# Attention scores from two row tiles of 64 rows, keys in a block diagonal half as wide

### What is the reference?

```python
qkv = (x @ qkv_w + qkv_b).reshape(B, N, 3, num_heads, Dh).transpose(2, 0, 3, 1, 4)
q, k, v = (qkv[0] * scale, qkv[1], qkv[2])
...
S_A = q @ jnp.swapaxes(k_m, -1, -2)
S_C = q_m @ jnp.swapaxes(k, -1, -2)
S_B = q_m @ jnp.swapaxes(k_m, -1, -2)
maxC = S_C.max(axis=-1, keepdims=True)
expA = jnp.exp(S_A - S_A.max(axis=-1, keepdims=True))
expC = jnp.exp(S_C - maxC)
...
pinv = moore_penrose_iter_pinv(expB, pinv_iters)
prod = expA @ (pinv @ (expC @ v_aug))
```

### What does the change do?

The queries and keys of 4 heads now lie on each half of the 128 rows in a first arrangement, f = 0: heads 0 to 3 on rows 0 to 63, heads 6 to 9 on rows 64 to 127. In the second, f = 1, the other 2 heads of each six lie on the first 32 rows of each half, and on the other 32 rows are columns that a mask of zeros removes. The block diagonal is 4 x 65 columns for f = 0 and 2 x 65 for f = 1, on all 128 rows. The scores of an image are four matmuls with 64 rows each: the upper half of the rows writes the first bank, the lower half the second. To place the columns, the weights of queries and keys come by four transfers of 96 x 4 pieces of 256 bytes and those of the values by two more, where there were two transfers with whole rows; the biases come by four transfers of 4-byte values after a memset on VectorE, where there was one. The projections of queries and keys have 128 stationary columns where they had 96. The memsets of rows 96 to 128 go.

```diff
@@ -98,10 +98,10 @@
 
         tokw = sb("tokw", [128, KT, D])
         tokb = sb("tokb", [128, D])
-        wqkv_h = sb("wqkv_h", [DA, 3 * D])
-        wqkv_l = sb("wqkv_l", [DA, 3 * D])
-        qkb = sb("qkb", [CH, 4])
-        qbs = sb("qbs", [CH, 2])
+        wqkv_h = sb("wqkv_h", [DA, 512 + D])
+        wqkv_l = sb("wqkv_l", [DA, 512 + D])
+        qkb = sb("qkb", [128, 4])
+        qbs = sb("qbs", [128, 2])
         vb = sb("vb", [128, D])
         wp_h = sb("wp_h", [DA, D])
         wp_l = sb("wp_l", [DA, D])
@@ -111,7 +111,8 @@
         bgb = sb("bgb", [128, E])
         ident = sb("ident", [128, 128])
         root = sb("root", [1, 128])
-        mask = sb("mask", [CH, HH])
+        mask = sb("mask", [128, 8])
+        quad = sb("quad", [128, 4])
 
         hid = sb("hid", [128, TILES, D])
         mv = sb("mv", [128, TILES, 2])
@@ -125,10 +126,12 @@
         xT_l = sb("xT_l", [DA, 2, N])
 
         qT = [front.take(4 * N).rearrange("p (f m n) -> p f m n", f=2, m=2) for s in range(2)]
-        kT = [front.take(4 * N)[0:CH].rearrange("p (f m n) -> p f m n", f=2, m=2) for s in range(2)]
+        kT = [front.take(4 * N).rearrange("p (f m n) -> p f m n", f=2, m=2) for s in range(2)]
 
         spare = sb("spare", [128, 4 * HH * N])
-        kbd = [t.rearrange("p (f m h n) -> p f m h n", f=2, m=2, h=HH) for t in (front.take(4 * HH * N), spare[:, :])]
+        kbd = [[t[:, 0:8 * N].rearrange("p (m h n) -> p m h n", m=2, h=4),
+                t[:, 8 * N:12 * N].rearrange("p (m h n) -> p m h n", m=2, h=2)]
+               for t in (front.take(12 * N), spare[:, 0:12 * N])]
         rmax = sb("rmax", [N, 2, H])
         sdiff = [front.take(H * N)[0:N].rearrange("p (h n) -> p h n", h=H) for m in range(2)]
         xexp = [front.take(H * N)[0:N].rearrange("p (h n) -> p h n", h=H) for m in range(2)]
@@ -395,8 +398,12 @@
             sp.dma_start(tokw[:, :, :], tok_w).then_inc(w_in, 16)
             patches(0)
             patches(1)
-            sp.dma_start(wqkv_h[:, :], qkv_w[0:DA, :]).then_inc(qkv_in, 16)
-            sp.dma_start(wqkv_l[:, :], qkv_w[DA:D, :]).then_inc(qkv_in, 16)
+            for dst, rows in ((wqkv_h, slice(0, DA)), (wqkv_l, slice(DA, D))):
+                for f in range(2):
+                    sp.dma_start(dst[:, 256 * f:256 * f + 256].rearrange("p (c n) -> p c n", c=4),
+                                 qkv_w[rows, NPATCH * f:NPATCH * f + 4 * CH].rearrange("p (c n) -> p c n", c=4)[
+                                     :, :, 0:NPATCH]).then_inc(qkv_in, 16)
+                sp.dma_start(dst[:, 512:512 + D], qkv_w[rows, 2 * D:3 * D]).then_inc(qkv_in, 16)
             for t in range(2, PAIRS):
                 patches(t)
             for dst, src in ((wp_h[:, :], proj_w[0:DA, :]), (wp_l[:, :], proj_w[DA:D, :]),
@@ -486,10 +493,8 @@
             pool.tensor_copy(iota_f[:, :], iota_i[:, :]).then_inc(eidx_ok, 1)
 
             pool.wait_ge(eidx_ok, 11)
-            for s in range(2):
-                pool.memset(qT[s][CH:ROWS], 0.0).then_inc(rows_zero, 1)
-                pool.memset(kbd[s][CH:ROWS], 0.0).then_inc(rows_zero, 1)
-            pool.wait_ge(rows_zero, 4)
+            pool.wait_ge(mask_ok, 3)
+            pool.tensor_tensor(quad[:, :], mask[:, 0:4], mask[:, 4:8], ALU.add).then_inc(mask_ok, 1)
             for m in range(2):
                 pool.tensor_tensor(head_row[:, m, :], ident[:, 32 * m:32 * m + HH],
                                    ident[:, 64 + 32 * m:64 + 32 * m + HH], ALU.add).then_inc(masks_ok, 1)
@@ -500,13 +505,13 @@
 
 
                 pool.wait_ge(k_ok, 2 * i + 2)
-                for f in range(2):
+                for f, h in ((0, 4), (1, 2)):
                     pool.tensor_tensor(
-                        kbd[s][0:CH, f], kT[s][:, f].unsqueeze(2).broadcast_to([CH, 2, HH, N]),
-                        mask[:, :].unsqueeze(1).unsqueeze(3).broadcast_to([CH, 2, HH, N]), ALU.mult,
+                        kbd[s][f], kT[s][:, f].unsqueeze(2).broadcast_to([128, 2, h, N]),
+                        quad[:, 0:h].unsqueeze(1).unsqueeze(3).broadcast_to([128, 2, h, N]), ALU.mult,
                     ).then_inc(kbd_ok, 1)
 
-            pool.wait_ge(mask_ok, 3)
+            pool.wait_ge(mask_ok, 4)
             spread_k(0, 0)
             spread_k(1, 1)
             pool.wait_ge(emb_done, PAIRS)
@@ -646,8 +651,13 @@
 
             act.dma_start(tokb[:, :], tok_b.partition_broadcast(128)).then_inc(tokb_in, 16)
             act.dma_start(hid[0:B, PAIRS, :], cls_tok[0, 0:1, :].partition_broadcast(B)).then_inc(cls_in, 16)
-            act.dma_start(qkb[:, :], qk_b).then_inc(qkv_in, 16)
             act.dma_start(vb[:, :], v_b.partition_broadcast(128)).then_inc(vb_in, 16)
+            act.wait_ge(qkb_zero, 1)
+            with nc.allow_non_contiguous_dma("two bias values a row, 192 rows in all"):
+                for f, n in ((0, NPATCH), (1, CH - NPATCH)):
+                    for u in range(2):
+                        act.dma_start(qkb[NPATCH * u:NPATCH * u + n, f:f + 3:2],
+                                      qk_b[NPATCH * f:NPATCH * f + n, u:u + 3:2]).then_inc(qkv_in, 16)
 
             def deviation1(n, cols):
 
@@ -678,9 +688,9 @@
                     act.wait_ge(score_done, 2 * i - 2)
                     act.wait_ge(kbd_ok, 2 * i - 2)
                 for f in range(2):
-                    act.activation(qT[s][0:CH, f].rearrange("p m n -> p (m n)"), bank[1][0:CH, 130 * f:130 * f + 130],
+                    act.activation(qT[s][:, f].rearrange("p m n -> p (m n)"), bank[1][:, 130 * f:130 * f + 130],
                                    ACT.Identity, bias=qbs[:, f:f + 1], scale=DH ** -0.5).then_inc(q_ok, 1)
-                for f, src in ((0, bank[1][0:CH, 260:390]), (1, bank[0][0:CH, 256:386])):
+                for f, src in ((0, bank[1][:, 260:390]), (1, bank[0][:, 256:386])):
                     act.activation(kT[s][:, f].rearrange("p m n -> p (m n)"), src,
                                    ACT.Identity, bias=qkb[:, 2 + f:3 + f], scale=1.0).then_inc(k_ok, 1)
 
@@ -1403,8 +1413,9 @@
                     pe.wait_ge(k_ok, 2 * i)
                 xh, xl = (x[:, :, :].rearrange("p m n -> p (m n)") for x in (xT_h, xT_l))
                 for f in range(4):
-                    dst = bank[1][0:CH, 130 * f:130 * f + 130] if f < 3 else bank[0][0:CH, 256:386]
-                    last = two(dst, wqkv_h[:, CH * f:CH * f + CH], wqkv_l[:, CH * f:CH * f + CH], xh, xl)
+                    dst = bank[1][:, 130 * f:130 * f + 130] if f < 3 else bank[0][:, 256:386]
+                    cols = slice(256 * (f % 2) + 128 * (f // 2), 256 * (f % 2) + 128 * (f // 2) + 128)
+                    last = two(dst, wqkv_h[:, cols], wqkv_l[:, cols], xh, xl)
                 last.then_inc(qk_done, 1)
 
             def project_v(i, m):
@@ -1423,9 +1434,10 @@
                 if not isinstance(i, int) or i:
                     pe.wait_ge(g_ok, 2 * i + m - 1)
                     pe.wait_ge(w_ok, 2 * i + m - 1)
-                for f in range(2):
-                    last = pe.matmul(sx[m][0:N, f, 0:HH * N], qT[s][:, f, m, :],
-                                     kbd[s][:, f, m, :, :].rearrange("p h n -> p (h n)"), start=True, stop=True)
+                for f, cols in ((0, slice(0, 4 * N)), (1, slice(4 * N, 6 * N))):
+                    for u in range(2):
+                        last = pe.matmul(sx[m][0:N, u, cols], qT[s][halves[u], f, m, :],
+                                         kbd[s][f][halves[u], m].rearrange("p h n -> p (h n)"), start=True, stop=True)
                 last.then_inc(score_done, 1)
 
             def transposes(i, m):
```

More of the change, by code:

```diff
@@ L286, in build @@
                              "before_ok"))
-        xtv_zero, zero_ok, rows_zero = (sem(n) for n in ("xtv_zero", "zero_ok", "rows_zero"))
+        xtv_zero, zero_ok, qkb_zero = (sem(n) for n in ("xtv_zero", "zero_ok", "qkb_zero"))
         eye_ok, masks_ok, wedge_ok = (sem(n) for n in ("eye_ok", "masks_ok", "wedge_ok"))
@@ L338, in build @@
         block = ctx.enter_context(nc.Block())
-        QKV, LATE = 3 * 16, 6 * 16
+        QKV, LATE = 10 * 16, 6 * 16
         def edge_number(g, n, k):
@@ L474, in _ @@
             pool.affine_select(out=mask[:, :], in_=mask[:, :], compare_op=ALU.is_ge, fill=0.0, base=0,
-                               pattern=[[-DH, HH]], channel_multiplier=1).then_inc(mask_ok, 1)
+                               pattern=[[-DH, 8]], channel_multiplier=1).then_inc(mask_ok, 1)
             pool.wait_ge(mask_ok, 2)
             pool.affine_select(out=mask[:, :], in_=mask[:, :], compare_op=ALU.is_ge, fill=0.0, base=DH - 1,
-                               pattern=[[DH, HH]], channel_multiplier=-1).then_inc(mask_ok, 1)
+                               pattern=[[DH, 8]], channel_multiplier=-1).then_inc(mask_ok, 1)
             pool.wait_ge(tri_ok, 1)
@@ L721, in _ @@
             deviation1(2, slice(FIRST, PAIRS))
-            act.wait_ge(rows_zero, 4)
             act.wait_ge(zero_ok, 2)
@@ L849, in _ @@
```

(4 more changed lines are left out.)

### Where does the old version spend its time?

How to read it: one execution, slowest core, us unless ns; L and a number is a source line. 1 busy time by engine, 2 the same in 40 slices (tenths; PEclk the granted TensorE clock), 3 DMA queues, 4 the chain that set the end, 5 groups by cost and what they waited for, 6 DMA issues and landing times.

```text
span 521.8 us, 21324 instructions
## 1 busy us (share of the span) xinstructions
PE 473.0 (91%) x8649; PEld 377.5 (72%) x8649; DVE 338.2 (65%) x884; ACT 270.9 (52%) x1047; POOL 269.8 (52%) x570
## 2 busy tenths in 40 slices
PE   7989999997999879998998979998778999999991
PEld 7867777775776567675776757676566999999991
DVE  4346777777588878789688988987684333333321
ACT  1135555554467666776567756765121544555540
POOL 5222332250468865788368865786023255566632
PEclk9979999999999999999999999999556999999997
DMA  7268000000100000000000011120011133323322
GB/s 256 101 261 351 3 0 0 1 1 1 63 4 4 4 4 5 19 4 21 3 4 19 6 33 36 34 66 19 10 25 39 17 46 46 48 40 45 42 29 23
DMA packets 12829, 22.63 MB, mean 43 GB/s; under 512 B 2400, under 2 KB 9728, under 8 KB 12608
## 3 DMA queue, kind: packets, MB, share of 16 engines
q1 hardware_dynamic: 7696, 16.38, 9.1%
q0 software_dynamic: 4608, 4.72, 6.5%
q10 hardware_dynamic: 432, 0.21, 0.2%
HBM read 17.25 MB, written 4.06 MB: 41 GB/s over the span
## 4 chain that ended last, share of the span: by engine, by line
PE 62%; POOL 17%; DVE 6%; issue 5%; DMA 4%; ACT 4%; SPq 1%; POOLq 0%; DVEq 0%; ACTq 0%
POOL area L590 10%; PE sx L1443 6%; PE sx L1714 6%; PE sx L1532 5%; PE sx L1549 5%; PE sx L1427 4%; PE sx L1539 4%; PE bank L1729 4%; PE duo L1729 4%; PE sx L1718 4%; POOL edge_s L570 3%; DMA out<-area,idx_add 3%; PE sx L1434 3%; POOL dot_turn L572 2%; PE sx L1376 2%
## 5 line engine op out<-in xcount | busy, mean ns | idle before, releaser
L1532 PEld LDWEIGHTS sx<-area 64*64 64x64 f32 x4608 | 87.7, 134 | 27.0 <-issue 6.6
L1532 PE MATMUL sx<-area 64*64 64x65 f32 x4608 | 90.7, 220 | 1.4 <-issue 1.3
L1549 PE MATMUL sx<-spare,outer_l 64*64 64x390 f32 x768 | 87.9, 503 | 0.0
L640 POOL DMA_INDIRECT out<-area,idx_add x24 | 40.6, 1693 | 51.8 <-DVE area L1345 27.4
L590 POOL TENSOR_TENSOR area<-area,eye_stay 128x390 f32<-128x390 f32 x48 | 46.3, 977 | 2.0
L1047 DVE SCALAR_TENSOR_TENSOR area<-area,sx 128x780 f32<-128x780 f32 x48 | 45.8, 955 | 0.3
L572 POOL COPY dot_turn<-dot 128x1 f32<-128x1 f32 x144 | 31.5, 218 | 19.5 <-DVE dot L1066 13.6
L826 ACT ACTIVATE area<-sx,area 128x128 f32<-128x128 f32 x144 | 39.7, 374 | 2.4 <-PE sx L1718 1.8
L1509 PE MATMUL bank<-ident,col 64*64 64x64 f32 x384 | 29.8, 227 | 10.1 <-DVE col L1042 6.6
L1714 PE MATMUL sx<-area 128*128 128x128 f32 x288 | 37.5, 282 | 1.6 <-issue 0.8
L816 ACT COPY area<-duo 128x128 f32<-128x128 f32 x24 | 6.4, 265 | 61.6 <-PE duo L1706 61.6
(11 more groups left out here) (312 smaller groups left out, 1124.9 us busy)
## 6 DMA issues: line engine op xcount, KB each, us to landing
w2a<-w SPq DMA_DIRECT2D x1, 4608.0 KB, 14.2
area<-xp SPq DMA_DIRECT2D x8, 384.0 KB, 8.7
big<-w SPq DMA_DIRECT2D x1, 3072.0 KB, 22.1
big<-w SPq DMA_DIRECT2D x16, 96.0 KB, 2.5
front<-b SPq DMA_DIRECT2D x1, 768.0 KB, 3.7
x_rows<-front SPq DMA_DIRECT2D x16, 48.0 KB, 2.0
out<-hid SPq DMA_DIRECT2D x16, 48.0 KB, 2.3
tokw<-tok_w SPq DMA_DIRECT2D x1, 576.0 KB, 5.7
```

The lines of the kernel that those rows point to most:

```text
L640: pool.indirect_dma_start(out=out, out_offset=bass.IndirectOffsetOnAxis(ap=idx_add[:, j:j + 1], axis=0), in_=yout[j % 2], in_offset=None, ...
L1532: pe.matmul(P[k][halves[t], u, h, :], src[halves[u], t, h, 0:NPATCH], src[halves[u], t, h, :], start=(h == 0), stop=False)
L1549: last = pe.matmul(P[k][halves[t], u].rearrange("p h n -> p (h n)"), outer_l[k][halves[u], t, :], outer_r[k][halves[u]].rearrange("p h n - ...
```

### How fast was the old version?

| what | value |
|---|---|
| median of three runs | 524.67 us (521.74 to 525.08) |
| the profiled execution | 523.58 us, span 521.8 us |
| TensorE matmul busy, share of the span | 473.0 us, 91% |
| VectorE, ScalarE, GpSimd busy | 338.2, 270.9, 269.8 us |
| chain of waits: TensorE, GpSimd, VectorE, DMA | 62%, 17%, 6%, 4% |
| scores, line 1427, share of the chain | 4% |
| spreading of keys, line 504, of all pairs | 23.8 us busy, 16 instructions |

### What did the forecast say?

The prediction took TensorE, without visible idle time in the attention loop, as the bound. Its terms, -9.5 us for score groups, +1 us of waits and +3 us at the start, sum to -5.5 us: 519 us, range 513.5 to 525.5 us.

### What happened to the run time?

New time over old: 0.9862, so faster.

The changed kernel takes 515.61 us, the median of four runs (514.65 to 518.5), against 523.2 us for the kernel before on the same footing: a ratio of 0.9862 with a 95% interval of 0.9829 to 0.9895. A second series gave 0.9915 (0.984 to 0.9991); that ratio leaves out, as slow, one run of 523.53 us, which is over 1.5% above the fastest of its series. The profiled execution took 518.5 us with a span of 516.8 us, so it is the slowest of the first four runs.

A forecast was written before the change was run, and what follows sets the result against it.

The forecast's parts named there:

- two row tiles at once: Attention loop, scores of an image: two row tiles work side by side, each over 390 columns, half the time if overlap is full.
- The size of the group: Attention loop: the four score matmuls of an image take 0.75 us in place of 1.31 us, a gain of 0.56 us.
- the 9 us for 16 groups: Attention loop: 16 groups of scores, all on TensorE's chain, together gain 9 us.
- The new waits: Attention loop: shorter scores use up the reserve between the second image's exponential and its transposes, adding 1 us over the loop.
- The start: Embedding: six weight issues in place of two, and small pieces, land the third pair's patches about 3 us later, costing 3 us.
- GpSimd: Attention loop: the halved spreading on GpSimd is off the path and gives nothing by itself.
- the time of one group at the lower level (1.2 GHz): Attention loop: one group of scores takes 2.60 us instead of 1.31 us, giving half a microsecond more gain.

### Why was the prediction right in its sum and wrong in two terms?

**The main cause: two row tiles at once.** In the attention loop TensorE has no idle time that the trace shows, so what shortens its matmuls shortens the loop. The prediction said that a group of scores, two matmuls over 390 columns one after the other, would become two tiles side by side. In the trace the group goes from 1.33 and 1.41 us to 0.81 us, and the period of a pair of images from 12.14 to 11.20 us. When both tiles were made to read the same 64 rows, everything else unchanged, the group went back to 1.43 and 1.46 us, the period to 12.48 us and the kernel to 524.74 us, no faster than before the change (ratio 1.002, 0.9966 to 1.0073). The two groups account for 1.27 of the 1.28 us that the period lost. The kernel with the same four matmuls in another order, on both halves, took 516.02 us beside it. The overlap is the gain. The Trainium skill, TensorEngine Tiling (Array Packing), Theoretical Speedup, gives up to 2 for a contraction of 64 rows; here 1.43 us against 0.81 us is 1.8.

**The size of the group.** The prediction put it at 0.75 us and the gain at 0.56 us, and named six shorter row-tile matmuls of the expert stage. Those pass 768 columns in 0.87 us, by which 780 columns would take 0.88 us; the 0.75 us lies between that and the 0.65 us of a full overlap, and no working led to it. The group came out at 0.81 us, but what it replaced took 1.33 and 1.41 us and not 1.31 us, so that the gain is 0.52 to 0.60 us and the 9 us for 16 groups stand. In that the two sizes erred the same way and offset each other there is some luck. Why a group takes 0.81 us and not 0.65 us, half of 1.31, no run isolates.

**The new waits: the right size by luck.** The prediction allowed 1 us of waits over the loop because the exponential's reserve would be used up. The two groups of a pair gain 1.12 us, the pair only 0.94 us; the 0.18 us between them, times seven periods, are 1.3 us. They lie in small parts: to the next start the transposes take 0.06 us longer, the projections 0.03 us, the values' projection 0.09 us. But the cause was another: with both tiles on the same 64 rows the exponential ended 0.82 us before its transposes began, and yet these took 0.76 us in place of the 0.71 us before the change, the projections 1.94 in place of 1.90 us, the values' projection 0.74 in place of 0.65 us. So these 0.18 us come with the new form of the matmuls and not with the exponential, of whose reserve 0.20 us were left; what in the form brings them, no run isolates.

**The start: the step that failed.** The prediction said that six issues in place of two, and many small pieces, would land the third pair's patches about 3 us later. In the first profile they were issued 2.55 us later and landed 0.80 us later; in three other profiles of forms with the same pieces TensorE began on them 1.0, 1.2 and 1.5 us later than before the change. The step counted the delay of the issue as a delay of the data. But the DMA engines are full from 8 to 12 us in both kernels, so that a later issue mostly shortens the time from issue to landing: it was 8.10 us before and 6.35 us after. The other way round it is the same: with the weights in whole rows the patches were issued at 3.61 us again, and landed 8.9 us later, at 12.5 us and not at 11.8 us. From 8 to 12 us the engines moved 249 and 296 GB/s after the change in place of 288 and 360, but with whole rows 270 and 293 GB/s, so that what is left of the delay is not shown to come from the pieces; its cause stays open. That kernel took 517.02 us, no faster than the changed one.

**The sum with the measured terms.** 9.0 us of groups, less 1.3 us and 0.8 to 1.5 us, are 6.2 to 6.9 us. Measured were 7.6 us (523.2 to 515.61 us), where the prediction had 5.5 us from 524.67 us and said 519 us. A second series of the same kernel gave 519.7 us beside 522.28 us, a ratio of 0.9915 in place of 0.9862, so the true gain may be smaller than 7.6 us. With nine matmuls that nobody reads added to both kernels, in TensorE's gap ahead of the attention loop, the medians differed by 7.75 us and the means by 5.3 us. Free of the clock is the attention stage of two executions that ran it at full clock, the kernel before with those nine matmuls and the changed kernel with its score matmuls in another order: 107.67 us against 100.25 us, or 7.42 us less.

**GpSimd** was rightly left out: its spreading of keys fell from 2.97 to 1.64 us a pair, and with that kept and the overlap removed the gain was nil.

**Left out of the prediction: the clock.** It took the time of one group at the lower level (1.2 GHz) as a gain of half a microsecond, and did not ask whether the low stretch behind the embedding would be the same after the change. It was 10 us long in place of 7, worth 1.7 us in that one execution, and the change does not bring it each time: two other profiles of changed forms, with the same gap of 1.82 us ahead, had none, and a third had one of 7 us.

### What carries over to other kernels?

Where TensorE has no idle time and a contraction can be laid out on two halves of 64 rows that write different banks, as the 96 rows of scores here, the gain per group is real time: here 1.27 us in the two groups of a pair and 1.28 us in its period. Before pricing a later DMA issue, look whether the DMA engines are already full at that moment; if they are, the data can land later by much less than the issue, here by 0.80 us for 2.55 us. With differences of one per cent, compare periods inside the loop and stretches at equal granted clock, and not two executions alone.

### What did the runs show of the hardware that was not expected?

The order of the four matmuls does not matter for the overlap. With both matmuls of the upper rows ahead of both of the lower rows the group takes 0.81 us, as with the rows alternating, although about 650 columns would pass one after the other if only neighbours in the program overlapped. In that run's trace the four records of 260 columns start first, and the four of 130 columns after them:

```profile
81.83 0.66 PE L1439 MATMUL sx<-front 64*65 64x260 f32 x4
```

So the lower rows' matmul of 260 columns ran ahead of the upper rows' matmul of 130 columns that stands before it in the program.

The lower clock does not follow from the gap ahead alone. After the same 1.82 us without a matmul it came in the profile of the changed kernel and in its repetition (both from about 33 to 43 us), later and for some 7 us with the weights in whole rows (from about 35 to 42 us), and did not come in two others, which stood at 1.00 from 32 to 44 us: the one with both tiles on the same rows and the one with the rows in turn. Filling that gap kept the clock up there in both kernels, and yet the median of the kernel before did not move (522.92 against 522.53 us), with runs in two clusters, four from 517.82 to 518.74 us and six from 522.88 to 523.86 us. Later gaps, at the end of attention and between groups of the pseudo-inverse, have their own low stretches; how they share the scatter was not settled. The Trainium skill, TensorE: Matmul & The Clock Gate, Part 1, calls the window by which the clock is set free-running, and the point of change variable from run to run; that agrees with low stretches that come and go behind an equal gap.

In two profiles, of the weights in whole rows and of the changed kernel with the nine matmuls, TensorE passed 8 records of the embedding from 8 to 10 us, where the first profiles of the kernels before and after have 15 and 14. The granted clock stands at 1.00 in these rows too; what slows TensorE there was not settled.
